# A two-layer transformer kernel: deeper rings, later exponentials and an earlier weight scaling around the second cross attention

## The diff under test

In the second cross attention the ring of keys grows from 4 to 8 items and that of key scales from 2 to 4. The key scales and the gathered rows move to other parts of one large buffer. Exponentials are issued 4 rows ahead instead of 6; scores stay 6 ahead. In the last group GpSimd scales the eight query and key pieces for the self attention; the value codes are loaded once the last row of the cross attention is weighed, and the first value scales with them. The first cross attention keeps its values.

```diff
-        RING = 4
-        ROWS = 2 * RING
-        CTX_AHEAD = RING
-        EARLY = 2
+        RING, SCALES = (8, 4) if layer else (4, 2)
+        ROWS = 8
+        CTX_AHEAD = 4
+        EARLY, EXP_AHEAD = 2, 4
...
+        PRE = (SCALES - 1) * R
...
-            key_scale = sc.sb("key_scale", [P, 2, R, S2])
+            key_scale = key_scales(ctxT)
...
-                    if codes and b % 2 and b < NB - 1:
-                        after.load_codes(sp, ("wq", "wk", "wv")[b // 2], i, codes_ahead)
+                    if codes and b in (1, 3):
+                        after.load_codes(sp, ("wq", "wk")[b // 2], i, codes_ahead)
+                    if scales and b >= NB // 2:
+                        scales(SCALE_SLOTS + b - NB // 2)
...
-            items(ITERS - 1)
-            sp.wait_ge(codes_ahead, 16 * 3 * SA_GROUPS)
-            sp.wait_ge(scales_ahead, 16 * SCALE_SLOTS * (P // FP4_ROWS))
+            items(ITERS - 1, scales=scales)
+            sp.wait_ge(weighed, ITERS * ST + PRE)
+            for g in range(SA_GROUPS):
+                after.load_codes(sp, "wv", g, value_codes_ahead)
+                scales(QK_PIECES + g)
+            sp.wait_ge(value_codes_ahead, 16 * SA_GROUPS)
+            for m in range(SCALE_SLOTS):
+                sp.wait_ge(scales_ahead[m], 16 * (P // FP4_ROWS) * (QK_PIECES // SCALE_SLOTS + 1))
...
-                    if s + AHEAD < ST:
-                        exp(i, s + AHEAD)
+                    if s + EXP_AHEAD < ST:
+                        exp(i, s + EXP_AHEAD)
...
+                pool.wait_ge(codes_ahead, 16 * QK_PIECES)
+                for m in range(QK_PIECES):
+                    pool.wait_ge(scales_ahead[m % SCALE_SLOTS], 16 * (P // FP4_ROWS) * (m // SCALE_SLOTS + 1))
+                    to = after.piece(*after.pieces[m])
+                    pool.tensor_tensor(to, to, after.scale_slot(m), ALU.mult).then_inc(scaled_ahead, 1)
...
+def key_scales(ctxT):
+
+    R = H * T // P
+    return ctxT[:, 3 * SA_WEIGHT:3 * SA_WEIGHT + 4 * R * S2].rearrange("p (n r s) -> p n r s", n=4, r=R)
...
-            for m, (name, g) in enumerate(pieces):
+            for m in range(QK_PIECES, len(pieces)):
+                name, g = pieces[m]
```

More of the change, by code:

```diff
@@ L173 @@
 SCALE_SLOTS = 4
+QK_PIECES = 2 * SA_GROUPS
 class KeyNorms:
@@ L389, in cross_attention @@
             got = next_rows(ctxT)
-            codes_ahead, scales_ahead = sc.sem("codes_ahead"), sc.sem("scales_ahead")
+            codes_ahead, value_codes_ahead = sc.sem("codes_ahead"), sc.sem("value_codes_ahead")
+            scales_ahead, scaled_ahead = [sc.sem(f"scales_ahead{m}") for m in range(SCALE_SLOTS)], sc.sem("scaled_ahead")
             placed, gathered = sc.sem("placed"), sc.pool_dma_sem(f"{sc.name}_gathered")
@@ L405, in cross_attention @@
         ctx_turned, ctx_kept = sc.sem("ctx_turned"), sc.sem("ctx_kept")
-        kscale_loaded = [sc.sem(f"kscale_loaded{n}") for n in range(2)]
+        kscale_loaded = [sc.sem(f"kscale_loaded{n}") for n in range(SCALES)]
         keys_ready, columns_stored, keys_stored = sc.sem("keys_ready"), sc.sem("columns_stored"), [
@@ L457, in _, with items @@
                 return
-            def items(i, codes=False):
+            def items(i, codes=False, scales=None):
                 for b in range(NB):
@@ L466, in items @@
                         src = rk_dram[bass.ds(item, 1), :, j * R:(j + 1) * R, :].rearrange("a c r s -> (a c) (r s)")
-                        sp.dma_start(key_scale[j * T:(j + 1) * T, b % 2, :, :].rearrange("p r s -> p (r s)"),
+                        sp.dma_start(key_scale[j * T:(j + 1) * T, b % SCALES, :, :].rearrange("p r s -> p (r s)"),
                                      src.unsqueeze(1).broadcast_to([RK_COPIES, T // RK_COPIES, R * S2])
-                                     ).then_inc(kscale_loaded[b % 2], 16)
-                    if codes and b % 2 and b < NB - 1:
-                        after.load_codes(sp, ("wq", "wk", "wv")[b // 2], i, codes_ahead)
+                                     ).then_inc(kscale_loaded[b % SCALES], 16)
+                    if codes and b in (1, 3):
+                        after.load_codes(sp, ("wq", "wk")[b // 2], i, codes_ahead)
+                    if scales and b >= NB // 2:
+                        scales(SCALE_SLOTS + b - NB // 2)
             for g in range(SA_GROUPS):
@@ L477, in _, with scales @@
             sp.wait_ge(n_made, ITERS * (G * NQ))
+            def scales(m):
+                if m >= SCALE_SLOTS:
+                    sp.wait_ge(scaled_ahead, m - SCALE_SLOTS + 1)
+                after.load_scales(sp, m, scales_ahead[m % SCALE_SLOTS])
             for m in range(SCALE_SLOTS):
-                after.load_scales(sp, m, scales_ahead)
-            items(ITERS - 1)
-            sp.wait_ge(codes_ahead, 16 * 3 * SA_GROUPS)
-            sp.wait_ge(scales_ahead, 16 * SCALE_SLOTS * (P // FP4_ROWS))
+                scales(m)
+            items(ITERS - 1, scales=scales)
[6 more added lines that the diff above has]
+                sp.wait_ge(scales_ahead[m], 16 * (P // FP4_ROWS) * (QK_PIECES // SCALE_SLOTS + 1))
         @block.tensor
@@ L529, in score @@
                 b, r = s // R, s % R
-                pe.wait_ge(weighed, i * ST + (s - 1 + R))
+                pe.wait_ge(weighed, i * ST + (s - 1 + PRE))
                 if r == 0:
@@ L663, in exp @@
                 if layer == 0:
-                    act.wait_ge(weighed, i * ST + s + 1 + R)
+                    act.wait_ge(weighed, i * ST + s + 1 + PRE)
                     scale, least = -1.0, top[:, col]
@@ L712, in iteration @@
                     act.wait_ge(rows_ready, i + 2)
-                for s in range(AHEAD):
+                for s in range(EXP_AHEAD):
                     exp(i + 1, s)
@@ L732, in _ @@
         def _(dve):
-            FIRST = 1 + AHEAD // ROWS_AT_ONCE
+            FIRST = 1 + EXP_AHEAD // ROWS_AT_ONCE
             LINKS = 1 + ST // ROWS_AT_ONCE
@@ L780, in weigh @@
                     if r == 0:
-                        dve.wait_ge(kscale_loaded[b % 2], i * (16 * HR * NB // 2) + 16 * HR * (b // 2 + 1))
-                    other, op, pick, start = key_scale[:, b % 2, r, :], ALU.mult, ALU.max, -3.4e38
+                        dve.wait_ge(kscale_loaded[b % SCALES], i * (16 * HR * NB // SCALES) + 16 * HR * (b // SCALES + 1))
+                    other, op, pick, start = key_scale[:, b % SCALES, r, :], ALU.mult, ALU.max, -3.4e38
                 dve.wait_ge(turned, i * ST + max(s - SR + 1, 0))
@@ L791, in shift_rows @@
                 b, r, cols = first // R, first % R, slice(first % SR, first % SR + ROWS_AT_ONCE)
-                dve.wait_ge(weighed, i * ST + (first + ROWS_AT_ONCE + R))
+                dve.wait_ge(weighed, i * ST + (first + ROWS_AT_ONCE + PRE))
                 apart(dve, passed)
@@ L843, in iteration @@
                     if s % ROWS_AT_ONCE == 0:
-                        if AHEAD <= s + EARLY < ST:
+                        if EXP_AHEAD <= s + EARLY < ST:
                             share_out(i, s + EARLY, link)
@@ L862, in iteration @@
                         weigh_rows(i + 1, s)
-                    for s in range(0, AHEAD, ROWS_AT_ONCE):
+                    for s in range(0, EXP_AHEAD, ROWS_AT_ONCE):
                         share_out(i + 1, s, link)
@@ L867, in iteration @@
                     add(i, t)
-            dve.sem_inc(weighed, R)
+            dve.sem_inc(weighed, PRE)
             every_last = ctxT[:, S2 - 1:KEYS:S2] if layer == 0 else None
@@ L1018, in _ @@
                 pool.wait_ge(gathered, (ITERS - 2) * (16 * G * K0) + 16 * K0)
+                pool.wait_ge(codes_ahead, 16 * QK_PIECES)
[3 more added lines that the diff above has]
+                    pool.tensor_tensor(to, to, after.scale_slot(m), ALU.mult).then_inc(scaled_ahead, 1)
 def next_rows(ctxT):
-    return ctxT[:, 3 * SA_WEIGHT:3 * SA_WEIGHT + 2 * K0 * D].rearrange("p (g k d) -> p g k d", g=2, k=K0)
+    return ctxT[:, 2 * SA_WEIGHT:2 * SA_WEIGHT + 2 * K0 * D].rearrange("p (g k d) -> p g k d", g=2, k=K0)
+def key_scales(ctxT):
+    R = H * T // P
+    return ctxT[:, 3 * SA_WEIGHT:3 * SA_WEIGHT + 4 * R * S2].rearrange("p (n r s) -> p n r s", n=4, r=R)
 def row_stats(dve, x_tile, stats, mv, link):
@@ L2015, in __init__ @@
         self.I = I
-        self.wq, self.wk, self.wv, self.wo = (big[:, n * SA_WEIGHT:(n + 1) * SA_WEIGHT] for n in range(4))
+        self.wq, self.wk, self.wo, self.wv = (big[:, n * SA_WEIGHT:(n + 1) * SA_WEIGHT] for n in range(4))
         self.scales = spare[:, :].rearrange("p (m c n) -> p m c n", m=SCALE_SLOTS, c=NC)
@@ L2095, in _ @@
                 weights.load_codes(sp, "wo", g, codes_loaded)
-            for m in range(SCALE_SLOTS, len(pieces)):
-                sp.wait_ge(scaled, m - SCALE_SLOTS + 1)
+            for m in range(QK_PIECES + SCALE_SLOTS, len(pieces)):
+                sp.wait_ge(scaled, m - SCALE_SLOTS - QK_PIECES + 1)
                 weights.load_scales(sp, m, scales_loaded[m % SCALE_SLOTS])
```

(19 more changed lines are left out.)

## The program it belongs to

```python
def _L1_xattn_ref(hidden_states, encoder_hidden_states, Wq, Wk, Wv, Wo, gq, gk):
    q, k, v = ...                      # 16 heads of 128, for 64 items of 32 queries and 257 keys
    q = rmsnorm(q, gq)
    k = rmsnorm(k, gk)
    scores = jnp.einsum('bqhd,bkhd->bhqk', q, k) * scale
    attn = jax.nn.softmax(scores, axis=-1)
    out = jnp.einsum('bhqk,bkhd->bqhd', attn, v)
    return out.reshape(B, Sq, H * D) @ Wo

def _mxfp4_matmul(x, codes, scales, block_size=32):     # the self attention's q, k, v and output
    w = codes * jnp.repeat(scales, block_size, axis=0)
    return x @ w
```

## Where the time went without the edit

| what | before |
|---|---|
| median of 3 runs (lowest to highest) | 3049.93 us (3046.38 to 3054.54) |
| profiled execution, its time / its span | 3047.74 us / 3045.9 us |
| TensorE matmul busy over the span | 2772.8 us (91%) |
| VectorE / ScalarE / GpSimd busy | 1419.1 (47%) / 1342.5 (44%) / 681.2 us (22%) |
| mean granted TensorE clock | 0.972 |
| first key scale load of the second cross attention | issued at 1341.1 us |
| first instruction of the second self attention | 2162.4 us |

### Profiler output for the unedited kernel

One profiled execution on the slowest core, in us unless ns is written; L12 is line 12 of the kernel. 1 busy time (PEld: TensorE's weight loads), 2 busy tenths in 40 slices (PEclk: granted clock), 3 DMA queues, 4 the chain that ended last, 5 costly groups with the idle time before them and its releaser, 6 DMA issues. The chain is left out here.

```text
span 3045.9 us, 49566 instructions
## 1 busy us (share of the span) xinstructions
PE 2772.8 (91%) x13964; PEld 2090.3 (69%) x13964; DVE 1419.1 (47%) x4720; ACT 1342.5 (44%) x4875; POOL 681.2 (22%) x867
## 2 busy tenths in 40 slices
PE   6999999798999999887887788788799999997999
PEld 5888888686444444455665566556588888886887
DVE  3665455575777444444444444443133333332433
ACT  2555445465666666535334433444222222221333
POOL 1333222264455200142223222301500000000000
PEclk8999999899999999999999999999899999998999
DMA  5222111201400243134234422313600000000000
GB/s 166 61 61 66 48 48 47 102 0 37 148 5 1 75 119 112 43 95 130 79 80 106 119 63 70 93 59 109 128 15 0 0 0 0 0 0 28 11 7 10
DMA packets 158157, 178.12 MB, mean 58 GB/s; under 512 B 31884, under 2 KB 125513, under 8 KB 157411
## 3 DMA queue, kind: packets, MB, share of 16 engines
q1 hardware_dynamic: 131730, 148.13, 16.6%
q0 software_dynamic: 13824, 25.23, 3.9%
q10 hardware_dynamic: 12496, 3.57, 0.8%
HBM read 141.12 MB, written 48.28 MB: 62 GB/s over the span
## 5 line engine op out<-in xcount | busy, mean ns | idle before, releaser
L544 PE MATMUL xa_probsT_ps<-all_ident,xa_probs 128*128 128x128 f32 x1024 | 203.6, 281 | 82.8 <-ACT xa_probsT L677 77.8
L669 ACT ACTIVATE xa_probs<-xa_probs,xa_shift,xa_row_scale 128x257 f32<-128x257 f32 x256 | 152.6, 596 | 280.3 <-DVE xa_shift L794 278.6
L221 PE MATMUL rt_kn_key_ps<-moe_w_wk,all_big 128*128 128x512 f32 x560 | 248.6, 597 | 0.8 <-DVE moe_kn_stats L270 0.4
L544 PEld LDWEIGHTS xa_probsT_ps<-all_ident,xa_probs 128*128 128x128 f32 x1024 | 135.5, 144 | 162.3 <-DVE xa_probs L810 99.0
L2126 PE MATMUL sa_work_ps<-sa_xnT,all_big 128*128 128x128 f32 x2048 | 235.8, 278 | 10.3 <-ACT sa_xnT L2196 5.8
L2126 PEld LDWEIGHTS sa_work_ps<-sa_xnT,all_big 128*128 128x128 f32 x2048 | 234.1, 195 | 11.1 <-ACT sa_xnT L2196 6.1
L524 PE MATMUL xa_misc_ps<-xa_xnT,cross_folded 128*128 128x256 f32 x1024 | 232.9, 382 | 6.2 <-ACT xa_squares L653 5.6
L567 PE MATMUL xa_misc_ps<-cross_folded,xa_mixT 128*128 128x256 f32 x1024 | 229.3, 379 | 0.0
L524 PEld LDWEIGHTS xa_misc_ps<-xa_xnT,cross_folded 128*128 128x128 f32 x1024 | 194.9, 191 | 39.6 <-ACT xa_squares L653 12.2
L786 DVE CUSTOM_DVE_ANT_0 xa_probs<-xa_score_ps,xa_key_scale 128x257 f32<-128x257 f32 x256 | 105.5, 424 | 249.6 <-DMA xa_key_scale<-rk 103.1
L537 PE MATMUL xa_score_ps<-xa_pair,xa_qT 128*128 128x257 f32 x512 | 165.9, 416 | 57.0 <-DVE xa_top L786 55.2
(11 more groups left out here) (310 smaller groups left out, 5325.0 us busy)
## 6 DMA issues: line engine op xcount, KB each, us to landing
xa_key_scale<-rk SPq DMA_DIRECT2D x256, 128.5 KB
xa_pair<-pairs SPq DMA_DIRECT2D x64, 256.5 KB
pairs<-all_big SPq DMA_DIRECT2D x64, 128.5 KB, 2.9
xa_rows<-in_ctx_dram SPq DMA_DIRECT2D x64, 128.0 KB, 2.5
pairs<-xa_keys SPq DMA_DIRECT2D x64, 128.0 KB, 2.0
cross_folded<-in_L_ffn_w_gate_dram SPq DMA_DIRECT2D x32, 192.0 KB, 2.5
cross_folded<-in_L_ffn_w_up_dram SPq DMA_DIRECT2D x32, 192.0 KB, 2.7
xa_last_key<-in_ctx_dram SPq DMA_DIRECT2D x64, 64.0 KB, 3.3
```

Source lines behind the costliest of these rows:

```text
L221: pe.matmul(self.key_ps[m % self.banks][0:n, :], self.ctxT[:, c * P:c * P + n], self.wk[:, q * 512:(q + 1) * 512], start=True, stop=True). ...
L544: ins = pe.transpose(probsT_ps[s % 2][:, k * P:(k + 1) * P], probs[:, s % SR, k * P:(k + 1) * P], ident[:, :])
L669: act.activation(probs[:, s % SR, :], probs[:, s % SR, :], ACT.Exp, bias=least, scale=scale, accum_out=total[:, col]).then_inc(exped, 1)
```

## Forecast, written ahead of the run

A loop through the engines, no engine full, was taken to pace the second cross attention's rows. Two thirds of TensorE's 133 us of waits, about 85 us, with the seam at zero, gave 2965 us, between 2930 and 3005.

## Measured

Run time went down by 5.1%.

The changed kernel took 2895.89 us (median of 4 runs, 2894.66 to 2897.95) against 3052.23 us (3046.38 to 3054.63) for the kernel before: a ratio of 0.9491, 95% interval 0.9475 to 0.9508. It is 156 us faster, nearly twice what was forecast. The profiled execution took 2896.05 us, with a span of 2894.3 us; TensorE's matmuls are busy 2737.0 us (95%), and the mean granted clock is 0.977.

What follows compares the result with a forecast made beforehand.

Steps and rivals of the forecast that it cites:

- within the same idle time: Second cross attention: VectorE's 103 us of waits for key scales were taken as part of the idle time the exponentials' loop sets.
- the loop through ScalarE: Second cross attention's rows: exponential of row s+6 queues before kept row s+1, so TensorE waits; ScalarE idles 1.1 of 2.91 us.
- 85 of TensorE's 133 us of waits: Second cross attention: two thirds of TensorE's waits for kept rows (77.8 us) and tops (55.2 us) counted as gain.
- the upper end of 114 us: Second cross attention: loop of 13 pairs in 8 groups could give back up to 104 x 1.1 us.
- The picture of the queue: Second cross attention: the key scales' load waits behind a ring of 4 keys; 8 and 4 slots start items earlier.
- Three engines nearly equally loaded: Second cross attention: per two rows TensorE about 2.2 us, ScalarE and VectorE about 1.8, so only two thirds were counted.
- The seam: Start of self attention: TensorE's 3.71 us wait for GpSimd goes, later loads of about 4 MB cost a few us; net zero.
- The way to the other side: Cross attention: transposes wait for later exponentials and GpSimd's scaling stalls VectorE eight times: about 3068 us; slower had chance 0.04.

## Looking back

### Why the prediction was wrong

The forecast was about 85 us less, and the kernel took 156 us less: the direction was right, the size and the order of the causes were not.

**What set the time.** The main cause of the 156 us is that two limits stood over the rows of the second cross attention, one above the other, and the change removed both. The upper one was the loads: an item's keys could start only when the item four before was mixed, and its key scales only when the item two before was weighed, behind the keys in one queue. The lower one was the exponential, which stood in ScalarE's queue ahead of a kept row that TensorE needed. With the exponentials 4 ahead but the old rings the kernel took 3052.3 us, nothing gained; with the new rings but exponentials 6 ahead 2975.0 us; with both 2895.9 us; with neither, but the rest of the change, 3046.0 us. So the rings are worth 71 us by themselves, and the exponentials 79 us once the rings are there. Then TensorE runs the rows inside a group without a gap, 2.17 us for two rows instead of 2.91.

**The step that failed** is the statement that VectorE's 103 us of waits for key scales lie "within the same idle time" as the loop through ScalarE. They belonged to a limit of their own, and the higher one: the new rings took 71 us off with the exponentials left as they were, and without the rings the later exponentials took nothing off. The number stood in the profile before as the largest wait in front of VectorE's row instruction; the forecast read it as a companion of the loop and added nothing for it. The Trainium skill, in "Perfetto Trace Analysis" under "Identifying Performance Opportunities", says that a gap which repeats on the engine that should be full can mean too few buffers for the next tile. The runs agree for one of the two gaps: more slots took TensorE's waits for tops from 65.3 to 1.2 us and the time down by 71 us, and the other 79 us were a matter of order in ScalarE's queue.

**A term that the sum did not have.** The forecast counted idle time alone: 85 of TensorE's 133 us of waits. The trace shows 112 us of idle time gone from the stage (143.5 to 31.4 us), 27 more than counted, and besides 36 us less busy time of the same matmuls, while the granted clock of the stage rose from 0.96 to 0.99. That too came mostly with the loads: with the new rings but exponentials 6 ahead the matmuls were already 27 us shorter and the clock at 0.99. By the clock alone 656.8 us would become about 637 us (an estimate, 656.8 x 0.96 / 0.99); the other 16 us were not taken apart.

**The loop through ScalarE was found rightly, its rank was not.** The forecast put the exponentials first and gave them, with the rings, 85 us. They are worth 79 us, but only after the rings; that the two figures lie so close is luck, since the 85 stood for both parts. With the old rings TensorE's waits for kept rows went from 70.1 us to none, while its waits for tops went from 65.3 to 131.0 us. The 1.1 us that ScalarE idled in every two rows was no promise that they would come back. As the upper end of 114 us (104 pairs of rows at 1.1 us) it was also too high by the forecast's own figures: it gave TensorE 2.2 us of the 2.91, which leaves 0.7 us a pair, about 74 us.

**The picture of the queue was right but not whole.** The forecast said that the key scales' load waits behind a ring of four keys. Both rings held it. With 8 keys and 2 key scales the kernel took 3010.8 us (one run), and the queue waited for weighed rows; with 4 and 4 it took 3004.0 us, and the queue waited for mixes. With 4 and 4 and the key scales issued first, 2955.6 us: the order in the queue cost 48 us, and the keys' own load the other 60, seen as 58.2 us of scores waiting for keys and a granted clock of 0.95.

**"Three engines nearly equally loaded" was too careful.** The forecast kept a third of the 133 us back for collisions between them. Little of that came: of the 31.4 us that TensorE still idles in the stage, 20.8 are waits for tops, and 11.2 of these lie in the last group.

**The seam was put at zero and brought about 7 us.** With rings and exponentials as before, the early scaling, the later value codes and the new places took 3046.0 us, a ratio of 0.9977 (0.9962 to 0.9993). In the trace of the changed kernel the self attention gains 7.5 us, while the seam costs 1.8 us more.

**The way to the other side.** The forecast's way to a slower kernel was that transposes wait for the later exponentials and that GpSimd's scaling stalls VectorE eight times by some 2.4 us. The first did not come: TensorE waits 3.8 us for scaled rows in the whole stage. The second came three times, and TensorE waited 1.4 us for it. Dearer was what the forecast did not name: in the last group the one queue issues the self attention's weight scales among the items' loads, 2.9 to 4.5 us each time, and there lie 12.1 of the 19.1 us that VectorE still waits for key scales. No run has the rings and exponentials without the early scaling, so what this costs in the end was not measured.

### What to carry to other kernels

Before adding up waits, list the loops that pass through a stage, each with its own period: in-order queues, and rings whose slot is freed by a later step. The time is set by the slowest loop. Removing a faster one first only renames the idle time (70.1 us of waits for kept rows became 66 us more of waits for tops here), and it shows its worth once the slowest is gone, so such changes are judged together. For a ring, count from the step that frees a slot to the step that needs its data, and ask of one queue what else stands ahead of the load in it.

### What the runs showed of the hardware

GpSimd's multiplication can stop a VectorE instruction. In the last group of the changed kernel (timeline):

```profile
1991.19 2.35 POOL L1038 TENSOR_TENSOR all_big<-all_big,all_spare 128x1024 f32<-128x1024 f32 x1 [4.53 <-DMA all_spare<-in_L_attn_wk_scales_dram]
1991.25 2.70 DVE L825 TENSOR_SCALAR xa_probs<-xa_probs,xa_share 128x257 f32<-128x257 f32 x2
...
1993.75 0.44 PE L559 MATMUL xa_probsT_ps<-all_ident,xa_probs 128*128 128x128 f32 x2 [0.99 <-DVE xa_probs L825]
```

Two instructions that take 0.62 us together elsewhere took 2.70 us beside a GpSimd instruction of 2.35 us, and TensorE waited 0.99 us for them. This happened at three of the eight pieces (2.70 to 2.78 us). The Trainium skill, in "Trainium Architecture — The Big Picture" under "What this means for kernel authors", says that these two engines share a port pair under an exclusive lock; a stop as long as GpSimd's own instruction agrees with that. With the wait of 3.71 us in front of the self attention's second tile gone in return, the part as a whole still gained, about 7 us.

The same matmuls also got cheaper, and it was not idle time as such that had made them dear. The 2,783 matmuls of the stage were busy 620.6 us instead of 656.8, with the granted clock at 0.99, nearly all of it at the upper level of 2.4 GHz, instead of 0.96. With the new rings but exponentials 6 ahead they were busy 630.0 us at 0.99, though TensorE idled 103 us there, most of it in waits of at most 2.7 us for kept rows. With the old rings but exponentials 4 ahead they were busy 668.4 us at 0.91, with 142 us of idle time, most of it in waits of up to 6.8 us for tops, which in turn waited for loads. In these runs the lower clock goes with the long waits behind the loads, and not with the sum of the idle time; why was not tested.
